# Two graph layers: the first 176 edge tiles of the second layer summed by counts instead of gathers

### Which function is being tuned?

```python
# x: (6250, 256); src, dst, edge_type: 200000 edges, sorted by dst; 8 relations
h = relu(layernorm(x))
agg = segment_sum(h[src], dst)                      # layer 1: one row of h per edge
x = x + (relu(((1 + eps) * h + agg) @ W1 + b1) @ W2 + b2)
h = relu(layernorm(x))                              # "h1" in the kernel
hx = einsum('ni,rio->rno', h, weight)               # layer 2
agg = segment_sum(hx[edge_type, src], dst)
x = x + agg * 0.5**0.5 + h_bias + (h @ loop_weight) * 0.5**0.5
```

### What does the change do?

The first 22 groups (176 tiles) of layer 2 are no longer gathered. Their edges are counted per source, relation and target node: 8 x 49 x 4 = 1,568 columns per tile, in four PSUM banks of 392. The counts go into a table of 16 target nodes, which is multiplied by the rows of h1; by the rule that lays out the tables there are 53 bins of counts and 7 tables. For this all 49 blocks of h1 are loaded once into places that layer 1 has left, and the blocks' transposes for the last product are made from there. The counting is laid out over the first 60 of the 174 gathered groups that remain. The ring of sums uses two PSUM banks while counting lasts, and four after it; block 0's final comes after the counting.

```diff
+    B1, W1N = 4, 16
+    HG1 = 22
+    HT1 = HG1 * KT
+    KEYS1 = R * NA * B1
+    KB = KEYS1 // 4
+    NE1 = 3
+    NR1 = NG - HG1
+    REGIONS1 = ((0, 56, 8), (56, 112, 4), (112, HT1, 2))
+    bins1, supers1 = hot_layout(N, E, REGIONS1, W1N, B1)
+    HOT1 = 60
+    tiles1_by, dense1_by, dense1_at = hot_tables(bins1, supers1, DENSE, KT * (HOT1 + 2), KT * HOT1 - 4, 2,
+                                                 (0.66, 1.0, 0.86, 0.22, 1.1, 2.4), 1)
...
+        COUNT1, DENSED1 = (2, 3, 6, 7), 5
...
+            for n, (view, tiles) in enumerate(homes):
+                sp.wait_ge(s_made, HT + 2 * n)
+                first_row = home_start[n] * P
+                sp.dma_start(view, h1_rows[first_row:first_row + tiles * P, :].rearrange(set_rows, p=P)
+                             ).then_inc(s_resident, 16)
...
+            pool.wait_ge(s_super, NSUP)
+            nc.gpsimd.memset(cnt1, 0.0)
+            nc.gpsimd.memset(front_flat, 0.0).then_inc(s_clear, 1)
+            pool.wait_ge(s_hT, last_low)
+            nc.gpsimd.memset(typed_flat, 0.0).then_inc(s_typed0, 1)
             pool.wait_ge(s_h1st, 16 * NT)
-            for g in range(NG):
-                gather(NR + g, g, h1_rows, src_idx[:, g])
+            for g in range(HG1, NG):
+                gather(NR + g - HG1, g, h1_rows, src_idx[:, g])
...
+                dve.wait_ge(s_count, max(HT, t - NE1 + 1))
+                nc.vector.tensor_scalar(e_key1[:, (t - HT) % NE1], iota_h[:], flat_typed[:, t - HT:t - HT + 1], None,
+                                        ALU.is_equal).then_inc(s_made, 1)
...
+            def evacuate_typed(n):
...
+                for b in range(4):
+                    if n >= 1:
+                        dve.wait_ge(s_evac, NBIN + 4 * (n - 1) + b + 1)
+                    cols = cnt1[:, :, 2 * b:2 * b + 2, bass.ds(off, B1)]
+                    nc.vector.tensor_tensor(cols, cols, bank[COUNT1[b]][:, 0:KB].rearrange(
+                        "p (r a w) -> p a r w", r=2, w=B1), ALU.add).then_inc(s_evac, 1)
...
+                if t >= HT:
+                    for b in range(4):
+                        if t == a and n > NBIN:
+                            pe.wait_ge(s_evac, NBIN + 4 * (n - 1 - NBIN) + b + 1)
...
+                        mm = nc.tensor.matmul(bank[COUNT1[b]][:, 0:KB], e_node[:, t // NN % 2, t % NN],
+                                              e_key1[:, (t - HT) % NE1, b * KB:(b + 1) * KB],
+                                              start=t == a, stop=t == z - 1)
...
+            def densify_typed(d):
+                i, k = divmod(d, DENSE)
+                c, a = divmod(k, NA)
+                if k == 0:
+                    pe.wait_ge(s_evac, NBIN + 4 * supers1[i][1])
+                    if i >= 1:
+                        pe.wait_ge(s_super, NSUP + i)
+                    else:
+                        pe.wait_ge(s_resident, 16 * len(homes))
+                        pe.wait_ge(s_added, NR)
+                mm = nc.tensor.matmul(bank[DENSED1][:, c * R * W1N:(c + 1) * R * W1N], h1_at[a][:, c * P:(c + 1) * P],
+                                      cnt1[:, a].rearrange("p r w -> p (r w)"), start=a == 0, stop=a == NA - 1)
...
-            for g in range(ROUNDS1):
-                if g in finals:
-                    turn_h1(finals[g])
-                if g < NG:
-                    scatter_typed(g)
-                if g in finals:
-                    final(finals[g], first_bin[min(g, NG)])
+            for r in range(ROUNDS1):
+                g = HG1 + r
+                for q in range(KT):
+                    s = LATE + KT * r + q
+                    if q == (0 if r >= QUIET else 4) and r in finals:
+                        turn_h1(final_no[finals[r]], finals[r], bank[BACK if r >= QUIET else FRONT], r >= QUIET)
+                    if g < NG:
+                        scatter_typed(g, q)
+                    for t in range(counted(s - 1), counted(s)):
+                        count(t)
+                    for d in range(dense_done(s - 1), dense_done(s)):
+                        densify(d)
+                if r in finals:
+                    final(final_no[finals[r]], finals[r], first_bin[min(g, NG)])
```

More of the change, by code:

```diff
@@ L33, in hot_layout, with hot_tables @@
     return bins, groups
-def hot_tables(bins, groups, dense, slots, end, most):
+def hot_tables(bins, groups, dense, slots, end, most, costs, buffers):
     last_tile = [bins[z - 1][1] for _, z in groups]
@@ L56, in lay @@
                 may_tile = k is not None and dve > 0 and t - t0 < most and (
-                    k < 2 or t > starts[k] or (dense_at[k - 2] is not None and s >= dense_at[k - 2] + 5))
+                    k < buffers or t > starts[k] or (
+                        dense_at[k - buffers] is not None and s >= dense_at[k - buffers] + (5 if buffers > 1 else 1)))
                 if may_dense and may_tile:
@@ L236, in gnn_program @@
     first_bin = [sum(1 for a, _ in type_bins if a < g * KT) for g in range(NG + 1)]
+    CALM = HG1 + HOT1 + 2
+    bin_bank, bin_former = [], []
+    for n, (a, _) in enumerate(type_bins):
+        bin_bank.append(n % 2 if a < CALM * KT else n % 4)
+        bin_former.append(max((i for i in range(n) if bin_bank[i] == bin_bank[n]), default=None))
     def bin_needs(n):
@@ L244, in final_ready @@
     def final_ready(j):
-        for r in range(1, NG):
-            if node_at(r * KT) - DRIFT >= P * (j + 1):
-                return r
-        return NG
+        for r in range(1, NR1):
+            if node_at((HG1 + r) * KT) - DRIFT >= P * (j + 1):
+                return r
+        return NR1
+    JOIN = final_ready(0)
     finals = {}
-    for j in range(NT):
-        r = final_ready(j)
+    for r, j in sorted((max(final_ready(j), 0 if j else HOT1 + 2), j) for j in range(NT)):
         while r in finals:
@@ L255, in gnn_program, with typed_part, bins_after, group_of @@
         finals[r] = j
-    ROUNDS1 = max(finals) + 1
+    QUIET = HOT1 + 3
+    final_order = [finals[r] for r in sorted(finals)]
+    final_no = {j: n for n, j in enumerate(final_order)}
+    ROUNDS1 = max(finals) + 2
+    assert final_order[0] == 1 and sorted(final_order[k] for k in range(NT) if final_order[k]) == [
+        j for j in final_order if j]
+    def typed_part(g, q):
+        tiles = tiles_of(g)
+        every = []
+        for n in range(first_bin[g], first_bin[g + 1]):
+            a, z = type_bins[n][0] - g * KT, min(type_bins[n][1] - g * KT, tiles)
+            every += [(n, c, k, k == a, k == z - 1) for c in range(C) for k in range(a, z)]
+        return every[len(every) * q // KT:len(every) * (q + 1) // KT]
+    def bins_after(r, q):
+        r, q = (r, q - 1) if q else (r - 1, KT - 1)
+        if not 0 <= r < NR1:
+            return []
+        return [n for n, c, _, _, last_one in typed_part(HG1 + r, q) if c == C - 1 and last_one]
     def tiles_of(g):
         return WHOLE + 1 if g == NG - 1 else KT
+    def group_of(seq):
+        return HG + seq if seq < NR else HG1 + seq - NR
     def rows_count(seq):
[L263 to L266, removed]
+        return 16 * sum(tiles_of(group_of(n)) for n in range(seq % SLOTS, seq + 1, SLOTS))
     h0_rows = nc.dram_tensor("h0_rows", (NT * P, D), F32, kind="Internal").ap()
@@ L359, in gnn_program @@
         TCOLS = C * R * (RING + EDGE)
+        typed_flat = late(0, TCOLS).rearrange("p (r n) -> p r n", r=C * R)
         typed_sums = late(0, TCOLS).rearrange("p (c r n) -> p c r n", c=C, r=R)
[L361 to L365, removed]
@@ L366, in gnn_program @@
-        out_sb = [late(LATER + (5 + n) * D, D) for n in range(2)]
-        h1_in = [late(LATER + (7 + n) * D, D) for n in range(2)]
-        assert LATER + 9 * D <= HCOLS + 2 * CCOLS
+        CNT1 = NA * R * W1N
+        cnt1 = late(HCOLS, CNT1).rearrange("p (a r w) -> p a r w", a=NA, r=R)
+        SCOLS = C * R * P
+        front_flat = late(HCOLS + CCOLS, SCOLS).rearrange("p (r n) -> p r n", r=C * R)
+        front_sums = late(HCOLS + CCOLS, SCOLS).rearrange("p (c r n) -> p c r n", c=C, r=R)
@@ new lines, in gnn_program, with tiles_at @@
+        wrel = store[:, 0:C * R * D].rearrange("p (c r d) -> p c r d", c=C, r=R)
+        wloop = store[:, C * R * D:C * (R + 1) * D].rearrange("p (c d) -> p c d", c=C)
+        h1t = bias_r[:].rearrange("p (c n) -> p c n", c=C)
+        rest_in = [w1[:, n] for n in range(2)]
+        out_sb = [w2[:, n] for n in range(2)]
+        assert CNT1 <= CCOLS and C * (R + 1) * D <= C * (HOTW + RING + SLACK) and TCOLS <= HCOLS
+        def tiles_at(view, n):
+            return view.rearrange("p (t d) -> p t d", t=n)
@@ new lines, in gnn_program @@
+        homes = []
+        for a, n in ((TCOLS, (HCOLS - TCOLS) // D), (HCOLS + CCOLS + SCOLS, (CCOLS - SCOLS) // D)):
+            homes += [(tiles_at(late(a + D * t, D * min(4, n - t)), min(4, n - t)), min(4, n - t))
+                      for t in range(0, n, 4)]
+        homes += [(more[:], 3), (tiles_at(keys[:, 0:3 * D], 3), 3), (tiles_at(lows[:, HT1:HT1 + 2 * D], 2), 2),
```

(134 more changed lines are left out.)

452 lines of the change are left out of this document (263 added, 189 removed).

### What does the profiler show before the change?

One profiled execution on the slowest core, in us unless ns is written; L12 is line 12 of the kernel. 1 busy time (PEld: TensorE's weight loads), 2 busy tenths in 40 slices (PEclk: granted clock), 3 DMA queues, 4 the chain that ended last, 5 costly groups with the idle time before them and its releaser, 6 DMA issues.

```text
span 3171.2 us, 47631 instructions
## 1 busy us (share of the span) xinstructions
PE 2380.2 (75%) x15502; PEld 2200.4 (69%) x15502; DVE 1364.8 (43%) x3891; ACT 704.8 (22%) x1536; POOL 2341.5 (74%) x2357
## 2 busy tenths in 40 slices
PE   2789999999999755556666666667676777878888
PEld 1578899999999655555566566666666766767766
DVE  7766666666775311111222223333332335444453
ACT  5766555545442200000000000000000000000101
POOL 3777777777777577777777777777777777777774
PEclk8899999999999877777787788888888888999999
DMA  7333444444444433333333333334333334334432
GB/s 220 116 114 112 122 119 124 127 117 122 129 125 122 135 115 102 103 103 108 108 108 108 108 108 111 109 108 116 111 111 110 114 111 115 114 115 116 121 114 77
DMA packets 172539, 368.67 MB, mean 116 GB/s; under 512 B 43323, under 2 KB 96505, under 8 KB 172290
## 3 DMA queue, kind: packets, MB, share of 16 engines
q0 software_dynamic: 112512, 307.12, 33.9%
q1 hardware_dynamic: 59100, 56.09, 5.6%
q10 hardware_dynamic: 678, 2.40, 0.3%
HBM read 338.16 MB, written 27.27 MB: 115 GB/s over the span
## 4 chain that ended last, share of the span: by engine, by line
POOL 47%; issue 15%; PE 2%; DVE 1%; DVEq 1%; DMA 1%; ACT 0%; ACTq 0%
POOL rows L665 47%; PE psum L1538 1%; DVEq L1243 1%; DMA rest_rows<-x 0%; DVE big L1253 0%; PE psum L1510 0%; DMA rows<-h_rows,src_idx 0%; PE psum L1532 0%; DVE onehot L1119 0%; DVEq L1253 0%; DVE onehot L1128 0%; DVE stats L1185 0%; DVE x L1183 0%; DVEq L1250 0%; PE psum L1469 0%
## 5 line engine op out<-in xcount | busy, mean ns | idle before, releaser
L665 POOL DMA_INDIRECT rows<-h_rows,src_idx x2342 | 2324.0, 992 | 764.8 <-issue 707.9
L1510 PE MATMUL psum<-onehot,rows 128*128 128x128 f32 x6252 | 1043.4, 337 | 638.0 <-DMA rows<-h_rows,src_idx 579.1
L1510 PEld LDWEIGHTS psum<-onehot,rows 128*128 128x128 f32 x6252 | 978.5, 246 | 707.9 <-DMA rows<-h_rows,src_idx 610.3
L1253 DVE TENSOR_TENSOR big<-big,psum 128x128 f32 x1628 | 395.5, 285 | 1132.8 <-PE psum L1510 971.9
L1449 PE MATMUL psum<-onehot,rows 128*128 128x80 f32 x3116 | 455.1, 271 | 40.4 <-DMA rows<-h_rows,src_idx 40.3
L1449 PEld LDWEIGHTS psum<-onehot,rows 128*128 128x128 f32 x3116 | 433.2, 197 | 65.2 <-DMA rows<-h_rows,src_idx 49.4
L1432 PE MATMUL psum<-big 128*128 128x128 f32 x2744 | 412.9, 279 | 8.8 <-DVE big L1091 8.8
L1432 PEld LDWEIGHTS psum<-big 128*128 128x128 f32 x2744 | 394.6, 194 | 23.3 <-DVE big L1091 9.8
L1538 PE MATMUL psum<-big 128*128 128x256 f32 x1568 | 348.1, 381 | 0.0
L1538 PEld LDWEIGHTS psum<-big 128*128 128x128 f32 x1568 | 299.7, 191 | 40.5
L1420 PE MATMUL psum<-e_key,e_node 128*128 128x490 f16 x784 | 279.3, 389 | 55.6 <-ACT e_node L765 25.0
(11 more groups left out here) (113 smaller groups left out, 776.5 us busy)
## 6 DMA issues: line engine op xcount, KB each, us to landing
rows<-h_rows,src_idx POOLq DMA_INDIRECT x2342
h_rows<-h SPq DMA_DIRECT2D x49, 128.0 KB
rest_rows<-x SPq DMA_DIRECT2D x49, 128.0 KB
big<-h_rows SPq DMA_DIRECT2D x49, 128.0 KB
big<-rest_rows SPq DMA_DIRECT2D x49, 128.0 KB, 2.9
rows<-in_x_dram SPq DMA_DIRECT2D x12, 512.0 KB, 9.1
h_rows<-big SPq DMA_DIRECT2D x12, 512.0 KB, 5.5
x_in<-in_x_dram SPq DMA_DIRECT2D x48, 128.0 KB
```

What stands on the lines that cost most here:

```text
L665: pool.indirect_dma_start(out=rows[:, b, k], out_offset=None, in_=table, in_offset=bass.IndirectOffsetOnAxis(ap=of[:, k:k + 1], axis=0),). ...
L1253: last = nc.vector.tensor_tensor(cols, cols, bank[BINS[n % 4]][:, c * P:(c + 1) * P].rearrange("p (r w) -> p r w", r=R), ALU.add)
L1510: last = nc.tensor.matmul(bank[BINS[n % 4]][:, c * P:(c + 1) * P], rows[:, b, k, c * P:(c + 1) * P], onehot[:, seq % 2, k], start=k == a, ...
```

### How fast was the old version?

| what | value |
|---|---|
| time, median of 3 runs | 3174.47 us (3170.32 to 3177.3) |
| time of the profiled execution | 3173.16 us |
| its span | 3171.2 us |
| GpSimd (POOL) busy | 2341.5 us, 74% |
| TensorE (PE) busy | 2380.2 us, 75% |
| VectorE (DVE) busy | 1364.8 us, 43% |
| ScalarE (ACT) busy | 704.8 us, 22% |
| chain that ended last | POOL 47%, of which line 665 47%; issue 15%; PE 2% |
| first gather of layer 2 | starts at 1102.08 us |

### What did the forecast say?

GpSimd's order of gathers was taken to set layer 2's end: 176 gathers out, 224 us, would give 2950 us, with the added work beside other gathers; plus 30 us for stalls and pace. Predicted 2982 us, range 2945 to 3050.

### What happened to the run time?

Run time went down by 7.1%.

The changed kernel took 2950.24 us (median of 4 runs, 2946.7 to 2952.73), the kernel before 3175.89 us (4 runs, 3170.32 to 3180.26): a ratio of 0.929, 95% interval 0.9278 to 0.9303, or 226 us less. The profiled execution took 2952.73 us, with a span of 2950.9 us.

What follows compares the result with a forecast made beforehand.

Steps and rivals of the forecast that it cites:

- 224 us at 1.27: Layer 2, GpSimd: 176 gathers leave the order of gathers at 1.27 us each, 224 us, which would give 2950 us.
- The work on the other engines hides: Layer 2: the added work lies on other engines, beside the first 62 groups (496 gathers, about 630 us).
- 605 of 630 us: TensorE beside the 62 groups: counts and tables about 325 us, scatters about 280 us at clock 0.99.
- Scaling layer 1's rows with columns: TensorE, layer 2: counts 1.14 us a tile, 200 us; 7 tables at 29.5 us, 206 us.
- the two together at 325 us: TensorE, layer 2: busy times of counts (200 us) and tables (206 us) overlap, about 325 us together.
- VectorE's new work: Layer 2: 176 keys of about 1.1 us and 53 bins of 4 x 0.54 us, some 310 us.
- as long as eight gathers take: VectorE in layer 2's counting phases: needs about the time of eight gathers, or slightly more.
- The clock's part of the forecast: TensorE, layer 2: 496 scatters take about 280 us at clock 0.99, against 364 us at the low 0.76.
- 30 us for stalls and pace: Added to the kernel's time; layer 1 ran at 1.28 us per gather with 15 us waited for TensorE.
- the sum of the gathers alone: Kernel time with only the 176 gathers taken out of GpSimd's order: 2950 us, before stalls and pace.
- The other side: Counts, evacuation and scatters wait in turn: 62 groups last 915 us, kernel about 3240 us; chance of slower 0.04.
- The clears: GpSimd: three new clears, an estimated 15 us, fit into its 23.4 us wait for the last h1 rows.

### Why was the prediction right?

**The main cause.** The kernel is 226 us faster because 176 gathers went out of the one order of gathers on GpSimd that sets the time of layer 2. In the trace of the kernel before, these 176 lasted 224.95 us, 1.28 us each; the forecast had 224 us at 1.27. With the gathers gone and nearly all of the work that replaces them left out, the kernel took 2938.8 us, only 11 us less than with the work; with half of the tiles gathered again it took 3059.1 us, 109 us more for 88 gathers.

**The work on the other engines hides: right, with some of its terms off.** The forecast had TensorE at 605 of 630 us beside the 62 gathered groups among which the counting is laid out; it was busy 583.5 of 662 us. Scaling layer 1's rows with columns was high for counts (1.14 us a tile forecast, 168.0/176 = 0.95 measured) and near for tables (29.5 us forecast, 190.55/7 = 27.2 measured). But the forecast took the two together at 325 us, as if they overlapped; they alternate and took 168.0 + 190.55 = 359 us. VectorE's new work was oversized: making the one-hot keys of a tile with 1,568 columns was put at 1.1 us and took 0.653, because most of the time of a small key does not grow with the columns (0.250 us with 8 columns, 0.368 with 490); keys and the adding of counts to the table together took 218 us and not 310. That VectorE would need about as long as eight gathers take while counting goes on was right for the densest groups: it was busy for 31.3 of 34.0 us there, though for half of the time over the whole stretch, and the gathers did not wait for it. The clock's part of the forecast held: the granted clock in this stretch was 0.96, most of the time at the higher of its two levels (2.4 GHz), and 0.79 in the same groups before.

**"30 us for stalls and pace": the size held, the step's reason failed.** The 62 groups became 25.9 us slower, but hardly any of that was a stall: GpSimd waited for TensorE for 5.6 us in the whole of layer 2. The gathers themselves became longer, and some 23 us of the 25.9 lie in gathers that meet one of two operations of VectorE: the making of a counted tile's keys, or a one-hot build, the 1.22 us in which it makes a gathered group's one-hot matrix. With nearly all of the added work left out but the keys whole, the time was 2950.6 us, as with all the work; with keys of 8 columns as well, 2938.8 us. So the length of the keys carries 10 to 12 us (by the traces and by the times), and counts, their adding and the tables under 4; the other 12 us or so stay when the work is gone, in gathers that meet a one-hot build (lengthened by 26.4 us then, 15.5 in the kernel before). Why the builds start at worse moments there stays open; with the change's merged adds undone it was no better (29.5 us).

**A term that the sum did not have.** The change also merges the two adds of a product's halves to the sums into one, which the forecast passed over. With the two adds put back alone the kernel took 2977.2 us: 27 us more, about 15 of them in the 111 groups behind the 62, where gathers are held beside one-hot builds for 56.9 us and not 41.8, and 6 behind the last gather, where VectorE's adds lie on the path. The measured time stands where the sum of the gathers alone had it (2950), and that is luck: a cost of 26 us that the forecast had and a gain of 27 us that it did not have cancelled. The forecast's 2982 (2950 and 30, and some 2 us that no term gives) was 32 us too high for want of that gain, and the result lies only 5 us above the lower end of the range.

**The other side did not come.** The forecast's slower way was counts, their adding to the table and scatters that wait for one another, 915 us for the 62 groups. They took 661 us. Work that is laid out too densely does hold the gathers up, but in another way: with the counting laid out over 30 groups instead of 60, the first 31 gathered groups took 479 us instead of 332, with 154.6 us of GpSimd waiting for scatters, and the kernel 3089.1 us (one execution). TensorE was then full, busy for 417.7 of the 479 us, and waited for VectorE for only 30 us. That three row buffers take up what is uneven over 60 groups fits the 5.6 us of waits, but another number of buffers was not tried. **The clears** of the table and the sums on GpSimd took 14.3 us, forecast 15, inside a wait of 23.4 us, as forecast.

### What carries over to other kernels?

When one engine's queue sets the time, price what leaves that queue by the queue's own rows, and give the replacing work to the other engines at the rate at which their idle time comes: the same work cost 11 us over 60 groups and 139 us more over 30. Look beyond waits: here GpSimd hardly waited (5.6 us) and still lost time, because its instructions got longer beside certain instructions of VectorE, so compare the duration of the queue's instructions with and without a neighbour. When a total comes out as a simple sum would have it, check each term against the trace: here a cost of 26 us and a gain of 27 us, of which the forecast had only the first, cancelled in the result.

### What did the runs show of the hardware?

A gather that starts while a one-hot build of VectorE runs, whose tensors both come from and go to SBUF, is held until that build ends. In the trace of the kernel before, sorted by when a build (1.22 us) starts after the start of the gather then running, the next gather grows like this (an undisturbed gather lasts 0.947 us, and the next one starts 0.30 us after its end):

| build starts after the running gather's start by | builds | next gather longer by | next gather ends after the build's end by |
|---|---|---|---|
| 0 to 0.15 us | 35 | 0.00 us | 0.90 us |
| 0.15 to 0.30 us | 23 | 0.05 us | 0.82 us |
| 0.30 to 0.45 us | 7 | 0.19 us | 0.82 us |
| 0.45 to 0.60 us | 20 | 0.38 us | 0.82 us |
| 0.60 to 0.75 us | 48 | 0.52 us | 0.82 us |
| 0.75 to 0.90 us | 18 | 0.65 us | 0.82 us |
| 0.90 to 1.05 us | 19 | 0.82 us | 0.82 us |
| 1.05 to 1.20 us | 19 | 0.96 us | 0.82 us |
| 1.20 to 1.25 us | 4 | 0.00 us | ends 0.31 us before it |

The gather that is already running is not lengthened in any of these rows (0.02 us at most on average), and a build that starts in the middle of a gather is not slower for it. The last row shows the edge: a build that starts within 0.03 us before a gather does not hold it, and itself lasts 1.27 us. A price of 0 to about 1.05 us per group (the gather of 2.00 us in the changed kernel) thus hangs on the moment at which a build starts, which is how an edit of VectorE's adds could move 15 us of gathers without changing any build. Keys of 1,568 columns hold gathers in the same way, but not one that starts in their first 0.05 us; keys of 8 columns (0.250 us) lengthened none of the 105 gathers that had only such a key beside them.

The Trainium skill, page "SBUF — State Buffer", section "SBUF: two separate sides", says that VectorE and GpSimd share a port pair as an exclusive lock, taken by operations of VectorE in a two-port mode or with two SBUF inputs (the latter only against a GpSimd operation that reads SBUF). These traces agree for the gather that starts second: the builds have two SBUF inputs and hold it, and adds with an input from PSUM do not. They differ on the other half, that whichever starts first holds the pair for its whole instruction: builds that start in the middle of a gather run their usual 1.22 us, and only those at its very start take up to 0.06 us longer.
